# A ring of five half chunks in place of three whole chunks

## The chip, the cores and the metric

The kernel runs on one core of one Trainium2 chip. Time is device microseconds of one launch. Of the kernel before, three timed runs gave a median of 1632.15 us (1629.49 to 1632.25).

## The reference

Two graph layers over N = 8192 nodes with 128 features, in float32. `adj` is an 8192 x 8192 matrix (256 MB), used by both layers.

```
x1  = layernorm(x + 0.9 * (adj @ x) + 0.1 * h)
fc  = x1 @ W + b
d   = rowsum(adj);  s = 1 / (sqrt(d) + 1e-8)
out = layernorm(x1 + (s[:,None] * adj * s[None,:]) @ fc)
```

The second layer needs `fc` of every node, and `fc` of a node needs the first layer's sum over its whole row of `adj`. A block of `adj` whose columns are already known to the second layer can serve both layers in one visit; the others are read twice.

## The kernel before

**Tiling.** The matrix is cut into chunks of 512 rows by 1024 columns (2.1 MB). A chunk lies in SBUF as 128 partitions by 16 groups by 256 columns: partition quarter `a` (32 partitions) holds column quarter `a`, and each of the 16 groups holds 32 rows. So a partition holds 16 KB of a chunk, as 16 pieces of 1 KB. `plan()` writes out the order of the 200 chunk steps; each step is worked in two batches (`PER_CHUNK` = 2), so there are 400 batches, n = 0 to 399, of four column slices each. 56 of the steps are "known": their batches feed two accumulators, one of each layer, with 20 products on TensorE where the other 144 steps, called light below, have 10 a batch. The first 26 steps are light, and the last 32; in between known steps stand alone or in pairs, with one to five light ones between them. In the first 16 steps x comes in as well, a part for every two chunks.

**What a batch does.** VectorE turns the slices by 32 x 32 blocks from `adj_in` to `turned` (line 427); in even batches the fourth slice goes to PSUM, `turned_ps` (line 432), and its low part is made on VectorE in the following batch (line 415). ScalarE casts slices one to three to the high part `high` (lines 579 and 583), GpSimd subtracts to get the low part (line 728), and TensorE multiplies slice zero in float32 (line 880), then the three highs (line 889), and one batch later the three lows (line 901). `turned` has four slots, `high` two. So VectorE may run four batches ahead of TensorE's last step, ScalarE two.

**Loads.** `adj_in` is a ring of three chunks (48 KB a partition). `load_adj(eng, quads, q)` (line 365) loads two quarters of a chunk with two DMAs of 512 KB: SyncE (SP) takes quarters 0 and 1, ScalarE (ACT) quarters 2 and 3, each on its own hardware queue. SP waits until the second batch of chunk q is turned and then issues chunk q + 3. ACT does so behind its cast of that batch, which itself needs the turn, the products two batches back and GpSimd's low part of two batches back. VectorE waits at a chunk's first batch for the slot's semaphore (16 for each of four DMAs).

**The start.** SP's queue gets x part 0, chunk 0, x part 1, chunks 1 and 2, and behind them `w_sb` and `b_sb` (lines 388 and 389). TensorE waits for both of these before its first product. Parts of x (two DMAs of 128 KB on each queue) are issued for every two chunks: ACT issues part c + 1 behind `prepare(c)`, which needs VectorE's sum of part c (line 408), which needs part c landed.

**Side work.** At the end of each row block of the first layer there are transposes, a layer norm, the dense product and a split of `fc`; at the end of one of the second layer a partial sum comes back from memory, is added, normalised and stored. GpSimd issues the DMAs of these. Their places are fixed batch counts behind the end of a block (`due`).

Of the kernel before, what the change touches and what calls it, by code (L numbers as in the profile page):

```python
# [12 lines left out]
P = 128  # L13
QUAD = 32
QUADS = P // QUAD
ROWS = 512
GROUPS = ROWS // QUAD
TILES = ROWS // P
CHUNK = 1024
CCOLS = CHUNK // QUADS  # L20
SLICES = CCOLS // QUAD
BATCH = 4
SPLITS = BATCH - 1
PER_CHUNK = SLICES // BATCH
RING = 3
SLOTS = 4
HIGHS = 2
LN_EPS = 1e-5
# [91 lines left out]
def bass_adj_resnorm(nc, x, adj, h, w, b, out):  # L120
# [5 lines left out]
    LOAD = 16 * QUADS  # L126
# [5 lines left out]
    LOADS = len(steps)  # L132
# [37 lines left out]
    for n, (v, _, k, _) in enumerate(batches):  # L170
        if visits[v][0] == LAST:
            if n == first_batch[v]:
                last_bank[v], bank_before[v] = free.pop(0)
            if n == end_batch[v] - 1:
                free.append((last_bank[v], (LAST, rank[v])))
# [6 lines left out]
    def new_x(n):  # L182

        c = n // (2 * PER_CHUNK) + 1
        return c if n % (2 * PER_CHUNK) == 1 and c < CHUNKS else None

    def by_vector(n):
        return n % 2 == 0

    adj_v = adj.rearrange("(i g h r) c -> i h r g c", g=GROUPS, h=2, r=QUAD)  # L190
# [8 lines left out]
    with ExitStack() as ctx:  # L199
        def sb(name, shape, dt=F32):  # L200
            return ctx.enter_context(nc.sbuf_tensor(name, shape, dt))

        def psum(name, shape):
            return ctx.enter_context(nc.psum_tensor(name, shape, F32))

        def sem(name):
            return ctx.enter_context(nc.semaphore(name))
# [13 lines left out]
        turned = [nc.alloc_sbuf_tensor_at(f"turned{t}", [P, BATCH, ROWS], F32, offset=at + y_bytes + t * slot_bytes)  # L221
                  for t in range(SLOTS)]
        low = [nc.alloc_sbuf_tensor_at(f"low{t}", [P, BATCH, ROWS], F32R, offset=at + y_bytes + t * slot_bytes)
               for t in range(SLOTS)]

        adj_in = sb("adj_in", [P, RING, GROUPS, CCOLS])
        high = sb("high", [P, HIGHS, SPLITS, ROWS], F32R)
        x_full = sb("x_full", [P, CHUNKS * FULLS, F])
        x_split = nc.alloc_sbuf_tensor_at("x_split", [P, CHUNKS * PER_CHUNK * SPLITS, 2, F], F32R, offset=x_at)
# [28 lines left out]
        turned_ps = psum("turned_ps", [P, ROWS])  # L258
# [34 lines left out]

        adj_loaded = [sem(f"adj_loaded{s}") for s in range(RING)]
        x_loaded = [sem(f"x_loaded{c}") for c in range(CHUNKS)]
# [13 lines left out]
        turned_ready = sem("turned_ready")  # L309
        turned_ps_ready = sem("turned_ps_ready")  # L310
# [45 lines left out]
        out_stored = [sem(f"out_stored{t}") for t in range(2)]  # L356
        out_stored_sp = [sem(f"out_stored_sp{t}") for t in range(2)]

        def load_adj(eng, quads, q):
            v, c, _ = steps[q]  # L360
            _, i, half = visits[v]
            slot = q % RING
            for a in quads:
                cols = slice(c * CHUNK + a * CCOLS, c * CHUNK + (a + 1) * CCOLS)
                eng.dma_start(adj_in[a * QUAD:(a + 1) * QUAD, slot, :, :],  # L365
                              adj_v[i, half, :, :, cols]).then_inc(adj_loaded[slot], 16)

        def load_x(eng, quads, c):
            for a in quads:
                eng.dma_start(x_raw[a * QUAD:(a + 1) * QUAD, c, :, :], x_v[c, a]).then_inc(x_loaded[c], 16)  # L370
# [3 lines left out]
        @block.sync  # L374
        def _(sp):
            def store_out(f):
                _, i, half = visits[ended[LAST][f]]
                sp.wait_ge(last_normed_ready, f + 1)
                for a in range(QUADS):
                    sp.dma_start(outt_v[i, half, a],  # L380
                                 last_normed[f % 2][a * QUAD:(a + 1) * QUAD, :, :]).then_inc(out_stored_sp[f % 2], 16)

            load_x(sp, (0, 1), 0)
            load_adj(sp, (0, 1), 0)
            load_x(sp, (0, 1), 1)
            load_adj(sp, (0, 1), 1)
            load_adj(sp, (0, 1), 2)
            sp.dma_start(w_sb[:, :], w).then_inc(const_loaded, 16)
            sp.dma_start(b_sb[:, :], b.rearrange("(a n) -> a n", a=1).to_broadcast((P, F))).then_inc(const_loaded, 16)
            for n in range(TOTAL):  # L390
                if n % PER_CHUNK == PER_CHUNK - 1:
                    q = n // PER_CHUNK + RING
                    if q < LOADS:
                        sp.wait_ge(turned_ready, n + 1)
                        load_adj(sp, (0, 1), q)
                if new_x(n) and new_x(n) + 1 < CHUNKS:
                    load_x(sp, (0, 1), new_x(n) + 1)
            for f in range(BY_SP, BLOCKS):
                store_out(f)
            for t in range(2):  # L400
                sp.wait_ge(out_stored[t], LOAD * (BY_SP // 2))
                sp.wait_ge(out_stored_sp[t], LOAD * ((BLOCKS - BY_SP) // 2))

        @block.vector
        def _(dve):
# [6 lines left out]
            def low_of_psum(n):  # L412
                t = n % SLOTS
                dve.wait_ge(high_ps_ready, n // 2 + 1)
                nc.vector.tensor_tensor(low[t][:, SPLITS, :], turned_ps[:, :],  # L415
                                        high[:, n % HIGHS, SPLITS - 1, :].bitcast(F32),
                                        ALU.subtract).then_inc(low_ps_ready, 1)

            def turn(n):
                q, k, t = n // PER_CHUNK, n % PER_CHUNK, n % SLOTS  # L420
                if k == 0:
                    dve.wait_ge(adj_loaded[q % RING], LOAD * (q // RING + 1))
                if n >= SLOTS:
                    dve.wait_ge(multiplied, n - SLOTS + 1)
                m = SPLITS if by_vector(n) else BATCH
                view = adj_in[:, q % RING, :, :].rearrange("p g (s c) -> p s g c", c=QUAD)
                nc.vector.transpose(turned[t][:, 0:m, :].rearrange("p s (g r) -> p s g r", r=QUAD),  # L427
                                    view[:, k * BATCH:k * BATCH + m, :, :]).then_inc(turned_ready, 1)
                if by_vector(n):
                    if n > 0:  # L430
                        dve.wait_ge(low_ps_ready, n // 2)
                    nc.vector.transpose(turned_ps[:, :].rearrange("p (g r) -> p g r", r=QUAD),  # L432
                                        view[:, k * BATCH + m, :, :]).then_inc(turned_ps_ready, 1)
                else:
                    low_of_psum(n - 1)

# [106 lines left out]
            for n in range(TOTAL):  # L543
                turn(n)
                if new_x(n):
                    sum_x(new_x(n))
                beside(n)
# [4 lines left out]
        def _(act):  # L552
            def prepare(c):
                act.wait_ge(x_summed, c + 1)
                nc.scalar.activation(x_shift[:, c % 2, :], x_sum[:, c % 2, :], ACT.Copy,
                                     scale=-1.0 / F).then_inc(x_shift_ready, 1)
                act.wait_ge(x_shift_ready, c + 1)
                for s in range(SLICES):
                    last = nc.scalar.activation(x_raw[:, c, s, 0:F - 1], x_raw[:, c, s, 0:F - 1], ACT.Identity,  # L559
                                                bias=x_shift[:, c % 2, s:s + 1])  # L560
                last.then_inc(x_shifted, 1)
                act.wait_ge(x_shifted, c + 1)
                act.wait_ge(x_ones, c + 1)
                view = x_raw[:, c, :, :].rearrange("p (k s) f -> p k s f", s=BATCH)
                full, split = x_of(c)
                nc.scalar.copy(full, view[:, :, 0, :]).then_inc(x_full_ready, 1)
                nc.scalar.copy(split[:, :, 0, :].rearrange("p (k s) f -> p k s f", s=SPLITS),  # L567
                               view[:, :, 1:BATCH, :]).then_inc(x_high, 1)
# [122 lines left out]
                    last_normalise(f)  # L691

            load_x(act, (2, 3), 0)
            load_adj(act, (2, 3), 0)
            load_x(act, (2, 3), 1)
            load_adj(act, (2, 3), 1)
            act.wait_ge(eps_ready, 1)
            act.wait_ge(row_ready, 1)
            prepare(0)
            load_adj(act, (2, 3), 2)  # L700
            for n in range(TOTAL):
                heighten(n)
                if n % PER_CHUNK == PER_CHUNK - 1 and n // PER_CHUNK + RING < LOADS:
                    load_adj(act, (2, 3), n // PER_CHUNK + RING)
                if new_x(n):
                    prepare(new_x(n))
                    if new_x(n) + 1 < CHUNKS:
                        load_x(act, (2, 3), new_x(n) + 1)
                beside(n)
# [268 lines left out]
```

## Time and profile before

| | |
|---|---|
| median of three runs | 1632.15 us |
| profiled execution, its own time | 1638.88 us |
| its span, first to last instruction | 1637.1 us |
| mean granted clock of TensorE | 0.993 |
| busy: TensorE, VectorE, ScalarE, GpSimd | 96%, 72%, 46%, 80% |
| moved | 450 MB, 275 GB/s over the span |

Busy shares are over the whole span, and stages differ, so the rows further down cut the span in stretches. "DMA" in such a row is the time in which DMA engines had packets in hand; it stands above 1 in all stretches and does not tell a full rate from a slow one, so the GB/s beside it is what is to be read. "Idle before" names what ended an engine's wait. DMA issues are shown on SPq and ACTq, the sequencers' queues.

### The profile page before, as it was taken

The page shows a single profiled execution, that of the slowest core. Times are in us where ns is not written, and L with a number is a line of the kernel's source. Part 1 is how long each engine was busy: PE and PEld are TensorE (multiplying, and loading weights), DVE is VectorE, ACT ScalarE, POOL GpSimd, SP SyncE. Part 2 cuts the span into 40 slices and gives each one's busy share as a digit, 9 for nine tenths or more (in the row PEclk, how much of TensorE's full clock was granted, in tenths as well). Part 3 has the DMA queues.
Part 4 walks back from the last instruction along what each step waited for, and adds up shares of the span by engine and source line. Part 5 has one row for each costly group of instructions (what it writes and reads, how often), then busy time and mean ns, then how long its engine had stood idle before and what let it go on. Part 6 is the DMA issues. An engine that isn't in the chain of part 4 may idle for free.

```text
span 1637.1 us, 17354 instructions
## 1 busy us (share of the span) xinstructions
PE 1570.5 (96%) x5984; PEld 1100.0 (67%) x5984; DVE 1174.5 (72%) x1353; ACT 756.0 (46%) x1170; POOL 1308.1 (80%) x648
## 2 busy tenths in 40 slices
PE   2989899999999999999999999999999999999997
PEld 1656667777777777777777777767767777676664
DVE  4878788787676666666576768676765776888875
ACT  4665555454444443434353435344433433456656
POOL 5999989888787777767587779687776787799997
PEclk9999999999999999999999999999999999999998
DMA  9999999999999999999999999999999999999994
GB/s 285 311 332 288 298 307 309 294 290 284 266 262 265 249 236 250 226 236 214 237 250 275 305 255 307 253 304 256 264 275 258 257 277 269 297 330 346 329 324 127
DMA packets 443255, 450.10 MB, mean 275 GB/s; under 512 B 17184, under 2 KB 437280, under 8 KB 443168
## 3 DMA queue, kind: packets, MB, share of 16 engines
q1 hardware_dynamic: 218144, 213.02, 51.6%
q10 hardware_dynamic: 215552, 211.84, 50.9%
q0 software_dynamic: 9472, 24.13, 4.9%
q8 instruction: 48, 0.79, 0.2%
q14 instruction: 39, 0.32, 0.1%
HBM read 438.44 MB, written 10.49 MB: 274 GB/s over the span
## 4 chain that ended last, share of the span: by engine, by line
PE 74%; POOL 9%; DMA 9%; DVE 4%; ACT 2%; issue 1%; SPq 1%; POOLq 0%; ACTq 0%; DVEq 0%
PE acc L889 34%; PE acc L880 21%; PE acc L901 17%; POOL low L728 7%; DMA adj_in<-in_adj_dram 5%; DMA x_raw<-in_x_dram 3%; DVE turned L427 2%; POOL out_dram L780 2%; ACT x_raw L559 1%; PE nat L934 1%; DMA b_sb<-in_L_gnn_b_dram 1%; SPq L365 1%; ACT high L579 0%; DVE x_sum L408 0%; PE nat L910 0%
## 5 line engine op out<-in xcount | busy, mean ns | idle before, releaser
L728 POOL TENSOR_TENSOR low<-turned,high 128x1024 fp32r<-128x1024 f32 (+1 forms) x400 | 1172.5, 2951 | 296.1 <-ACT high L579 294.1
L427 DVE STREAM_TRANSPOSE turned<-adj_in 128x1536 f32<-128x1536 f32 (+1 forms) x400 | 814.8, 2037 | 357.3 <-PE acc L901 299.2
L579 ACT CAST high<-turned 128x1024 fp32r<-128x1024 f32 (+1 forms) x400 | 505.8, 1265 | 825.4 <-PE acc L889 520.8
L889 PE MATMUL acc<-high,x_split 128*128 128x512 f32 x1728 | 598.7, 461 | 9.8 <-ACT high L579 9.8
L889 PEld LDWEIGHTS acc<-high,x_split 128*128 128x128 f32 x1728 | 326.5, 190 | 205.4 <-issue 116.9
L889 PE MATMUL acc<-high,y_split 128*128 128x512 f32 x1344 | 429.6, 428 | 0.0
L880 PE MATMUL acc<-turned,x_full 128*128 128x512 f32 x576 | 297.0, 597 | 31.9 <-DMA b_sb<-in_L_gnn_b_dram 29.1
L889 PEld LDWEIGHTS acc<-high,y_split 128*128 128x128 f32 x1344 | 253.0, 188 | 103.4 <-issue 48.6
L901 PE MATMUL acc<-low,x_split 128*128 128x512 f32 x864 | 283.4, 394 | 7.4 <-POOL low L728 7.3
L880 PE MATMUL acc<-turned,y_full 128*128 128x512 f32 x448 | 229.4, 594 | 0.0
L901 PE MATMUL acc<-low,y_split 128*128 128x512 f32 x672 | 226.9, 392 | 2.6 <-POOL low L728 2.5
L901 PEld LDWEIGHTS acc<-low,x_split 128*128 128x128 f32 x864 | 162.0, 189 | 48.3 <-POOL low L728 13.2
L415 DVE TENSOR_TENSOR low<-turned_ps,high 128x512 fp32r<-128x512 f32 x200 | 131.1, 656 | 23.9 <-ACT high L583 23.8
L901 PEld LDWEIGHTS acc<-low,y_split 128*128 128x128 f32 x672 | 125.8, 188 | 32.2 <-POOL low L728 4.6
L880 PEld LDWEIGHTS acc<-turned,x_full 128*128 128x128 f32 x576 | 105.2, 190 | 54.7 <-issue 29.1
L432 DVE STREAM_TRANSPOSE turned_ps<-adj_in 128x512 f32<-128x512 f32 x200 | 136.7, 684 | 0.0
L880 PEld LDWEIGHTS acc<-turned,y_full 128*128 128x128 f32 x448 | 83.3, 189 | 61.6 <-issue 53.8
L583 ACT CAST high<-turned_ps 128x512 fp32r<-128x512 f32 x200 | 115.7, 579 | 0.0
L486 DVE SCALAR_TENSOR_TENSOR nat<-nat,dinv_all,b_sb 128x128 f32<-128x128 f32 x64 | 18.1, 351 | 25.1 <-PE nat L934 25.1
L734 POOL DMA_DIRECT2D h_in<-in_L_gnn_h_dram x64 | 34.9, 553 | 0.4 <-issue 0.4
L734 POOL DMA_DIRECT2D resid<-in_x_dram x64 | 35.1, 555 | 0.0
L719 POOL TENSOR_TENSOR x_split<-x_raw,x_split 128x384 fp32r<-128x384 f32 x16 | 15.8, 1010 | 19.5 <-ACT x_split L567 19.5
(70 smaller groups left out, 474.3 us busy)
## 6 DMA issues: line engine op xcount, KB each, us to landing
adj_in<-in_adj_dram SPq DMA_DIRECT2D x400, 512.0 KB, 9.3
adj_in<-in_adj_dram ACTq DMA_DIRECT2D x400, 512.0 KB, 11.6
part_scratch<-normed POOLq DMA_DIRECT2D x19, 256.0 KB, 7.2
resid<-in_x_dram POOLq DMA_DIRECT2D x64, 64.0 KB, 6.8
h_in<-in_L_gnn_h_dram POOLq DMA_DIRECT2D x64, 64.0 KB, 7.0
part_in<-part_scratch POOLq DMA_DIRECT2D x16, 256.0 KB, 6.7
out_dram<-normed POOLq DMA_DIRECT2D x48, 64.0 KB, 5.6
x_raw<-in_x_dram SPq DMA_DIRECT2D x16, 128.0 KB, 11.1
```

The source lines that it names most:

```text
L415: nc.vector.tensor_tensor(low[t][:, SPLITS, :], turned_ps[:, :], high[:, n % HIGHS, SPLITS - 1, :].bitcast(F32), ALU.subtract).then_inc(lo ...
L427: nc.vector.transpose(turned[t][:, 0:m, :].rearrange("p s (g r) -> p s g r", r=QUAD), view[:, k * BATCH:k * BATCH + m, :, :]).then_inc(tur ...
L432: nc.vector.transpose(turned_ps[:, :].rearrange("p (g r) -> p g r", r=QUAD), view[:, k * BATCH + m, :, :]).then_inc(turned_ps_ready, 1)
L486: last = nc.vector.scalar_tensor_tensor(nat[:, t, :], nat[:, t, :], dinv_all[:, d:d + 1], b_sb[:, :], ALU.mult, ALU.add)
L579: nc.scalar.copy(high[:, n % HIGHS, parts, :], turned[t][:, 1:1 + parts.stop, :]).then_inc(high_ready, 1)
L583: nc.scalar.copy(high[:, n % HIGHS, SPLITS - 1, :], turned_ps[:, :]).then_inc(high_ps_ready, 1)
L728: nc.gpsimd.tensor_tensor(low[t][:, 1:1 + parts.stop, :], turned[t][:, 1:1 + parts.stop, :], high[:, n % HIGHS, parts, :].bitcast(F32), AL ...
L734: pool.dma_start(tile[a * QUAD:(a + 1) * QUAD, :, :], source[i, half, a]).then_inc(loaded, 16)
L780: pool.dma_start(outt_v[i, half, a], last_normed[f % 2][a * QUAD:(a + 1) * QUAD, :, :]).then_inc(out_stored[f % 2], 16)
L880: nc.tensor.matmul(to, full[:, k, :], turned[t][:, 0, :], start=begins_here, stop=False)
L889: last = nc.tensor.matmul(to, split[:, k * SPLITS + s, u, :], high[:, n % HIGHS, s, :], start=False, stop=False)
L901: last = nc.tensor.matmul(to, split[:, k * SPLITS + s, 0, :], low[t][:, 1 + s, :], start=False, stop=ends and s == SPLITS - 1)
```

## The change

The ring holds five half chunks, each of eight groups (8 KB a partition), so 40 KB in place of 48 KB. A half chunk g of chunk q lies at slot (2q + g) mod 5, and each slot has a semaphore. A half is loaded with four DMAs of 256 KB, two on each queue; the pieces stay 1 KB. Both halves of a chunk are needed by each of its batches. At the place where chunk q + 3 was issued, the second half of chunk q + 2 and the first half of chunk q + 3 are issued now; at the start, two and a half chunks are issued in place of three. Where the two halves of a chunk lie at slots 4 and 0 they are not next to each other, and each transpose of this chunk is issued in two pieces of eight groups; that is so at every fifth chunk.

```diff
-RING = 3
+RING = 5
+HALVES = 2
...
-        adj_in = sb("adj_in", [P, RING, GROUPS, CCOLS])
+        adj_in = sb("adj_in", [P, RING * GROUPS // HALVES, CCOLS])
...
-        def load_adj(eng, quads, q):
+        def load_adj(eng, quads, q, g):
...
-            slot = q % RING
+            slot = (HALVES * q + g) % RING
+            rows = GROUPS // HALVES
             for a in quads:
                 cols = slice(c * CHUNK + a * CCOLS, c * CHUNK + (a + 1) * CCOLS)
-                eng.dma_start(adj_in[a * QUAD:(a + 1) * QUAD, slot, :, :],
-                              adj_v[i, half, :, :, cols]).then_inc(adj_loaded[slot], 16)
+                eng.dma_start(adj_in[a * QUAD:(a + 1) * QUAD, slot * rows:(slot + 1) * rows, :],
+                              adj_v[i, half, :, g * rows:(g + 1) * rows, cols]).then_inc(adj_loaded[slot], 16)
...
             load_x(sp, (0, 1), 0)
-            load_adj(sp, (0, 1), 0)
+            load_adj(sp, (0, 1), 0, 0)
+            load_adj(sp, (0, 1), 0, 1)
             load_x(sp, (0, 1), 1)
-            load_adj(sp, (0, 1), 1)
-            load_adj(sp, (0, 1), 2)
+            load_adj(sp, (0, 1), 1, 0)
+            load_adj(sp, (0, 1), 1, 1)
+            load_adj(sp, (0, 1), 2, 0)
             sp.dma_start(w_sb[:, :], w).then_inc(const_loaded, 16)
...
             for n in range(TOTAL):
                 if n % PER_CHUNK == PER_CHUNK - 1:
-                    q = n // PER_CHUNK + RING
-                    if q < LOADS:
-                        sp.wait_ge(turned_ready, n + 1)
-                        load_adj(sp, (0, 1), q)
+                    q = n // PER_CHUNK
+                    sp.wait_ge(turned_ready, n + 1)
+                    if q + 2 < LOADS:
+                        load_adj(sp, (0, 1), q + 2, 1)
+                    if q + 3 < LOADS:
+                        load_adj(sp, (0, 1), q + 3, 0)
...
                 if k == 0:
-                    dve.wait_ge(adj_loaded[q % RING], LOAD * (q // RING + 1))
+                    for u in range(HALVES * q, HALVES * q + HALVES):
+                        dve.wait_ge(adj_loaded[u % RING], LOAD * (u // RING + 1))
...
+                rows, first = GROUPS // HALVES, HALVES * q % RING
+
+                pieces = [(first * rows, 0, GROUPS)] if first + HALVES <= RING else [(first * rows, 0, rows),
+                                                                                      (0, rows, GROUPS)]
+                for start, g0, g1 in pieces:
+                    view = adj_in[:, start:start + g1 - g0, :].rearrange("p g (s c) -> p s g c", c=QUAD)
+                    last = nc.vector.transpose(turned[t][:, 0:m, g0 * QUAD:g1 * QUAD].rearrange("p s (g r) -> p s g r", r=QUAD),
+                                               view[:, k * BATCH:k * BATCH + m, :, :])
+                last.then_inc(turned_ready, 1)
```

The transposes to `turned_ps` are cut in the same way, and ACT's issues are changed as SP's.

## Rows read from the trace of the kernel before

**Rows 1.** the page: busy time by engine, and the adj_in DMA issues.

```profile
PE 1570.5 (96%) x5984; PEld 1100.0 (67%) x5984; DVE 1174.5 (72%) x1353; ACT 756.0 (46%) x1170; POOL 1308.1 (80%) x648
...
adj_in<-in_adj_dram SPq DMA_DIRECT2D x400, 512.0 KB, 9.3
adj_in<-in_adj_dram ACTq DMA_DIRECT2D x400, 512.0 KB, 11.6
```

**Rows 2.** busy time by stretch (us, then each engine's, clock, DMA, GB/s).

```profile
0.00:30.00 30.00, 0.89 (x1) 0.50 (x2) 12.24 (x12) 11.86 (x26) 14.12 (x21) 1.00 1.00 294
30.00:60.00 30.00, 30.00 (x107) 20.81 (x105) 19.68 (x18) 16.68 (x27) 25.09 (x12) 1.00 1.12 281
60.00:130.00 70.00, 60.32 (x206) 39.92 (x205) 57.09 (x49) 47.06 (x82) 65.07 (x30) 0.95 1.12 326
...
150.00:220.00 70.00, 61.91 (x232) 41.10 (x232) 57.75 (x83) 36.49 (x60) 63.30 (x37) 0.98 1.10 298
220.00:1420.00 1200.00, 1200.00 (x4629) 851.89 (x4628) 837.94 (x900) 504.73 (x720) 922.04 (x427) 1.00 1.09 266
...
1440.00:1520.00 80.00, 80.00 (x304) 55.51 (x303) 70.74 (x89) 45.43 (x66) 77.77 (x39) 1.00 1.10 345
1520.00:1610.00 90.00, 83.77 (x311) 53.99 (x310) 72.87 (x130) 57.19 (x116) 89.74 (x63) 1.00 1.07 314
```

**Rows 3.** waits, 1520 to 1614 (us in total, times, longest us).

```profile
PEld acc L901 <- POOL low L728: 11.9, 14, 1.3
```

**Rows 4.** groups of GpSimd by form (busy, mean ns, idle before).

```profile
L728 POOL TENSOR_TENSOR low<-turned,high 128x1536 fp32r<-128x1536 f32 x200 | 700.8, 3504 | 229.1 <-ACT high L579 228.1
L728 POOL TENSOR_TENSOR low<-turned,high 128x1024 fp32r<-128x1024 f32 x200 | 479.7, 2398 | 67.0 <-ACT high L579 66.0
```

**Rows 5.** timeline, VectorE, 1454 to 1475 (start us, us, engine, line, op).

```profile
1460.26 1.78 DVE L427 STREAM_TRANSPOSE turned<-adj_in 128x1536 f32<-128x1536 f32 x1 [0.91 <-DMA adj_in<-in_adj_dram]
...
1462.55 2.27 DVE L427 STREAM_TRANSPOSE turned<-adj_in 128x2048 f32<-128x2048 f32 x1
...
1466.30 1.78 DVE L427 STREAM_TRANSPOSE turned<-adj_in 128x1536 f32<-128x1536 f32 x1 [0.91 <-DMA adj_in<-in_adj_dram]
```

**Rows 6.** waits of the whole run (same columns).

```profile
DVE turned L427 <- DMA adj_in<-in_adj_dram: 52.4, 34, 7.1
```

**Rows 7.** tile adj_in, 128 to 220: idle time ahead of its readers (us, times).

```profile
  DMA adj_in<-in_adj_dram: 15.8, 7
```

**Rows 8.** waits of VectorE, stretch 220 to 1420.

```profile
DVE turned L427 <- DMA adj_in<-in_adj_dram: 17.1, 13, 2.3
```

**Rows 9.** timeline of the start.

```profile
3.93 10.28 SPq L365 DMA_DIRECT2D adj_in<-in_adj_dram  x4
...
17.43 0.62 SPq L389 DMA_DIRECT2D b_sb<-in_L_gnn_b_dram  x1
...
29.11 2.05 PE L880 MATMUL acc<-turned,x_full 128*128 128x512 f32 x2 [29.11 <-DMA b_sb<-in_L_gnn_b_dram]
```

**Rows 10.** timeline, ScalarE, 99 to 123.

```profile
104.82 0.47 ACTq L370 DMA_DIRECT2D x_raw<-in_x_dram  x1
...
106.52 2.81 ACTq L365 DMA_DIRECT2D adj_in<-in_adj_dram  x2
...
113.57 0.86 ACTq L365 DMA_DIRECT2D adj_in<-in_adj_dram  x2
```

**Rows 11.** timeline, VectorE, 99 to 123.

```profile
109.96 2.27 DVE L427 STREAM_TRANSPOSE turned<-adj_in 128x2048 f32<-128x2048 f32 x1
...
115.42 1.22 DVE L408 TENSOR_REDUCE x_sum<-x_raw 128x8 f32<-128x1024 f32 x1 [2.62 <-DMA x_raw<-in_x_dram]
```

**Rows 12.** tile adj_in, 500 to 800: issue to landing.

```profile
DMA to landing us min/median/max: 5.0/9.1/15.9
```

**Rows 13.** timeline, ScalarE, 1454 to 1475.

```profile
1464.95 0.86 ACTq L365 DMA_DIRECT2D adj_in<-in_adj_dram  x2
...
1470.98 1.48 ACT L579 CAST high<-turned 128x1536 fp32r<-128x1536 f32 x1 [1.25 <-DVE turned L427]
```

**Rows 14.** timeline, GpSimd, 1454 to 1472.

```profile
1452.63 19.87 POOL L728 TENSOR_TENSOR low<-turned,high 128x1024 fp32r<-128x1024 f32 x7
```

**Rows 15.** groups of VectorE by form (same columns).

```profile
L427 DVE STREAM_TRANSPOSE turned<-adj_in 128x2048 f32<-128x2048 f32 x200 | 460.0, 2300 | 154.6 <-PE acc L901 154.4
L427 DVE STREAM_TRANSPOSE turned<-adj_in 128x1536 f32<-128x1536 f32 x200 | 354.7, 1774 | 202.8 <-PE acc L901 144.7 <-DMA adj_in<-in_adj_dram 52.4 <-issue 0.3
```

More of the change, by code:

```diff
@@ L425, in turn @@
                 m = SPLITS if by_vector(n) else BATCH
-                view = adj_in[:, q % RING, :, :].rearrange("p g (s c) -> p s g c", c=QUAD)
-                nc.vector.transpose(turned[t][:, 0:m, :].rearrange("p s (g r) -> p s g r", r=QUAD),
-                                    view[:, k * BATCH:k * BATCH + m, :, :]).then_inc(turned_ready, 1)
+                rows, first = GROUPS // HALVES, HALVES * q % RING
[6 more added lines that the diff above has]
+                last.then_inc(turned_ready, 1)
                 if by_vector(n):
@@ L431, in turn @@
                         dve.wait_ge(low_ps_ready, n // 2)
-                    nc.vector.transpose(turned_ps[:, :].rearrange("p (g r) -> p g r", r=QUAD),
-                                        view[:, k * BATCH + m, :, :]).then_inc(turned_ps_ready, 1)
+                    for start, g0, g1 in pieces:
+                        view = adj_in[:, start:start + g1 - g0, :].rearrange("p g (s c) -> p s g c", c=QUAD)
+                        last = nc.vector.transpose(turned_ps[:, g0 * QUAD:g1 * QUAD].rearrange("p (g r) -> p g r", r=QUAD),
+                                                   view[:, k * BATCH + m, :, :])
+                    last.then_inc(turned_ps_ready, 1)
                 else:
@@ L693, in _ @@
             load_x(act, (2, 3), 0)
-            load_adj(act, (2, 3), 0)
+            load_adj(act, (2, 3), 0, 0)
+            load_adj(act, (2, 3), 0, 1)
             load_x(act, (2, 3), 1)
-            load_adj(act, (2, 3), 1)
+            load_adj(act, (2, 3), 1, 0)
+            load_adj(act, (2, 3), 1, 1)
             act.wait_ge(eps_ready, 1)
@@ L699, in _ @@
             prepare(0)
-            load_adj(act, (2, 3), 2)
+            load_adj(act, (2, 3), 2, 0)
             for n in range(TOTAL):
                 heighten(n)
-                if n % PER_CHUNK == PER_CHUNK - 1 and n // PER_CHUNK + RING < LOADS:
-                    load_adj(act, (2, 3), n // PER_CHUNK + RING)
+                if n % PER_CHUNK == PER_CHUNK - 1:
+                    if n // PER_CHUNK + 2 < LOADS:
+                        load_adj(act, (2, 3), n // PER_CHUNK + 2, 1)
+                    if n // PER_CHUNK + 3 < LOADS:
+                        load_adj(act, (2, 3), n // PER_CHUNK + 3, 0)
                 if new_x(n):
```

## The prediction

> **What bounds the kernel now.** I read the page first: TensorE 96% busy, GpSimd 80%, VectorE 72%, and 800 DMAs of 512 KB that land 9.3 us (SP) and 11.6 us (ACT) after their issue [rows 1]. The change touches only loads and VectorE's turns, so it can cost only where a load comes late at TensorE, and the shares over the span do not tell where that is. The stretches do [rows 2]. TensorE has not begun at 30 us; from 30 to 60 it is full while the DMA moves only 281 GB/s; from 60 to 130 it lacks 9.7 us of 70 and from 150 to 220 8.1 us of 70; from 220 to 1420 it is full, 1200 of 1200 us, at 266 GB/s; from 1440 to 1520 it is full, but the DMA runs at 345 GB/s and GpSimd at 77.8 of 80 us; from 1520 to 1610 GpSimd is busy 89.7 of 90 us and TensorE waits for it 14 times [rows 2, 3].
>
> So where all steps are light three limits lie side by side. GpSimd needs 3.50 + 2.40 = 5.90 us a chunk [rows 4]. TensorE shows 304 matmuls in 80 full us, and a light chunk is 22 of them (2 + 6 + 3 a batch): 5.8 us. The DMA needs 2.097 MB / 345 GB/s = 6.08 us, and the trace has that period: two first turns start 6.04 us apart, each 0.91 us late for the load [rows 5]. Each queue carries half of it, 172 GB/s. Where known steps stand between, the DMA has time to spare.
>
> Over the whole run VectorE waits 52.4 us in 34 waits for adj_in [rows 6]. 15.8 us in 7 of these lie at 128 to 220 [rows 7], 17.1 us in 13 at 220 to 1420 [rows 8], where TensorE never feels them: it is full. The depth of the ring hides them. That depth is what the change cuts.
>
> **The change part by part.**
>
> *Lead lost.* The ring holds half a chunk less: 1.049 MB, which at 345 GB/s is 3.04 us of loading done ahead. That is no cost in each chunk; it is paid once each time the work passes from a stretch in which the ring is full to one in which the DMA can't keep up, if the lag then reaches a limiting engine.
>
> *The start.* TensorE's first product, at 29.11 us, waits for b_sb, issued by SP at 17.43 behind five loads of which four DMAs alone held SP for 10.28 us [rows 9]. One half chunk less stands ahead of it on SP's queue: 0.524 MB. At 172 GB/s that is 3.0 us, at the 147 GB/s a queue (half of 294) of the first 30 us [rows 2] 3.6 us; I take 3.3. VectorE and ScalarE have their first batches done by then, so TensorE starts at about 25.8 us. Is it kept? Between 30 and 60 us the DMA moves 281 of 345 GB/s, so it stands still for 5.6 us with a full ring, until VectorE gets a slot of `turned` free. In the changed kernel it takes up again 3.3 us earlier, but from a place 1.049 MB (3.04 us) further back. Where the loads then limit, this leaves 0.3 us: sum -0.3. If they don't limit, it is -3.3 (the bound for a gain).
>
> *The x parts, up to 130 us.* ACT's issue of an x part at 104.82 is followed by the sum of this part at 115.42, which had waited 2.62 us for it [rows 10, 11]: 10.6 us, most of it spent in line behind adj_in. From there it is x landed, sum, `prepare`, next issue. With 0.52 MB less ahead on its queue a part lands up to 3 us earlier. But the DMA is at 326 GB/s here [rows 2]; two chunks and a part of x are 4.72 MB, 14.5 us at this rate and 13.7 at 345. So at best 0.8 us for each of some five pairs, -4; at worst nothing. I take -1, nearer to nothing, as the lines are nearly full already.
>
> *Gaps in a queue.* A queue must never run dry where the loads limit. Reading off the margin: 5.0 us is the quickest landing of 0.524 MB [rows 12], 3.0 us of it at 172 GB/s, so 2.0 us pass around the data. In the stretch of [rows 5] a chunk's last piece lands as its turn starts, and the second turn ends 4.56 us later (1460.26 to 1462.55 + 2.27), when SP issues; ACT follows 0.13 us later, 1464.95 against 1464.82 [rows 13]. Call the landing of chunk q + 1 time 0, that of q + 2 then is at 6.08. In the changed kernel its queue has one more half behind that, till 9.1; the next is issued at 4.6 and flows from 6.6. Margin 2.5 us (before: 5.6). Where ACT's cast waits for GpSimd it issues later: at 113.57, with the turn ended at 109.96 + 2.27 = 112.23, so 1.34 us [rows 10, 11]. That still fits; a turn pushed back by a sum of x (1.22 us) on top of it does not quite. So a gap is the exception. Over the some 15 light chunks between 128 and 220, where TensorE really idles, the bounds are 0 and 1 us a chunk (15.8 us, the waits there doubled [rows 7]); I take 2 us.
>
> *Stretch 220 to 1420.* Each of the 13 waits could grow by 3.04 us, from 2.3 at the longest [rows 8] to 5.3. Known: TensorE covers 2.3 us wholly. VectorE runs up to four batches ahead and ScalarE two, and a light batch is 2.9 us, so the cover is nearer to 5 us. Bounds 0 and 13 x 3.04 = 40 us; I take 1.
>
> *The last light stretch.* Here I expect the real cost. Up to 1472 the loads press: GpSimd runs 19.87 us without a gap from 1452.63 and ends its seventh at 1472.50 [rows 14]; the cast that its next needs starts at 1470.98 and ends at 1472.46 [rows 13]. Its slack is 0.04 us. A load that comes 3.04 us later in that line makes GpSimd wait nearly as long, and from there it is GpSimd that sets the end (89.7 of 90 us). +3.0 (bounds 0, if it has slack again by 1520, and 6, if gaps come on top).
>
> *Cut transposes.* At 40 of 200 chunks three transposes become six: 120 more instructions on VectorE. 2300 ns for four slices and 1774 for three [rows 15] leave 526 a slice and 1774 - 3 x 526 = 196 ns fixed, so at most 24 us in all, 0.6 us a chunk of five. VectorE is busy 70.7 of 80 us even at its fullest [rows 2], so it covers them by idling less; two lie between a landing and a cast in a stretch in which the loads limit, and may add 0.3 us once. +0.3 (0 to 3). The second wait on a semaphore in each chunk and the additional issues (ACT takes 0.86 us for two beside a cast of 1.48 us; four then are 1.7 us, 0.2 beyond the cast, and ACT idles 1.25 us at such a place [rows 13]) I cost at nothing; SP only waits.
>
> *Size of a DMA.* The pieces stay 1 KB. The x parts, 128 KB a DMA, run among adj_in at 326 GB/s, against 345 without them [rows 2], so a loss of rate of at most 5%. The Trainium skill (DMA: Bandwidth & Descriptors, section Bandwidth) advises batches of at least 1 MiB and gives some 2 us fixed for each DMA; this speaks against halving. Here the 2.0 us above agrees, but at 512 KB the trace already has 345 GB/s, as several DMAs are under way at once. By that page alone (2.0 + 0.26 MB / 436 GB/s = 2.6 us in place of 3.2 us a DMA, one after the other) the loads would take 1.6 times as long; this estimate is not in the sum.
>
> Sum: -0.3 - 1 + 2 + 1 + 3.0 + 0.3 = +5.0 us. The profiled execution took 1638.88 us, 6.7 more than the median; carried over as a difference, the time is 1632.15 + 5.0 = 1637.2 us.
>
> **Rivals.**
>
> *No change.* The gain at the start is kept, as nothing limits between 130 and 150 us, and it pays for the last stretch: -3.3 + 3.3 = 0, 1632 us. For it: TensorE is full from 30 to 60. Against it: its 8.1 us idle from 150 to 220.
>
> *Faster: x comes sooner.* The parts of x leave the line behind adj_in: -4, with the start kept -3.3, and +3.0 at the end: -4.3 us, 1628 us. It decides if the stretch from 60 to 130 shows 340 GB/s or more and TensorE idles there 5 us or less. Against it: 326 GB/s is 94% of the most seen.
>
> *Loads at a lower rate, or gaps in each chunk.* 5% less rate in the light stretches: 6.08 becomes 6.4 us, 0.3 us for 26 + 13 chunks, +12 on top of 5: +17 us, 1649 us. For it: the margin falls from 5.6 to 2.5 us, and ACT's wait for GpSimd eats of it. Against: 512 KB loads show no such loss.
>
> **How the numbers follow.** Forecast 0.38; no change 0.32; faster 0.15; lower rate 0.15. A measurement of this kernel tells about 0.2%, 3.3 us, from no change; so faster means under 1628.9, slower over 1635.4. The forecast holds 1633.5 to 1642; a small part of it lies within 0.2%, and so does a part of the faster case. Chances: faster 0.14, same 0.35, slower 0.51. The range, 1629 to 1649, takes in most of each rival.
>
> **What would show it.** Right: the first product at 25 to 26.5 us; 60 to 130 with about the same idle time of TensorE; VectorE's waits for adj_in clearly above 52 us, at 220 to 1420 by more than half without a gap in TensorE of over 1 to 2 us; a gap of GpSimd of 2 to 3 us between 1440 and 1500, and nothing else lost behind it. Wrong: if GpSimd has no gap there, the lead was not what it lived on; if the stretch from 1440 to 1520 shows under 335 GB/s at a period over 6.2 us, the rate fell; if TensorE idles beyond 3 us at 220 to 1420, its cover was smaller than I took it to be.

## The result, and the profile after

The changed kernel takes 1651.07 us (median of four, 1648.6 to 1656.65) against 1632.2: ratio 1.0118, 95% interval 1.0105 to 1.0132, so 19 us slower. The direction was as forecast; the size was forecast as 5 us, and the time lies above the range (1629 to 1649).

The page of the changed kernel, the lines that answer to [rows 1]:

```profile
PE 1581.2 (96%) x5984; PEld 1094.3 (66%) x5984; DVE 1171.1 (71%) x1473; ACT 758.8 (46%) x1170; POOL 1308.7 (79%) x648
...
adj_in<-in_adj_dram SPq DMA_DIRECT2D x800, 256.0 KB, 7.6
adj_in<-in_adj_dram ACTq DMA_DIRECT2D x800, 256.0 KB, 9.0
```

The shares hardly move; the loads are twice as many and land sooner, since each is half the size and less stands in line. To find the 19 us one needs stretches, and a fair trace to compare with. The one of before on which the prediction rests took 6.7 us more than the median. So the kernel before was traced once more (the first experiment below): 1631.62 us, span 1629.8. Its stretches, with the columns of [rows 2]:

```profile
0.00:30.00 30.00, 2.22 (x3) 1.18 (x4) 12.24 (x12) 11.85 (x26) 13.34 (x19) 1.00 1.02 300
30.00:60.00 30.00, 28.74 (x105) 19.70 (x103) 20.18 (x18) 17.19 (x29) 27.18 (x14) 1.00 1.12 285
60.00:130.00 70.00, 61.33 (x201) 40.95 (x202) 56.06 (x49) 45.90 (x81) 62.99 (x29) 0.90 1.12 320
130.00:150.00 20.00, 20.00 (x80) 14.38 (x79) 14.93 (x12) 11.32 (x21) 19.01 (x7) 1.00 1.11 299
150.00:220.00 70.00, 64.97 (x254) 44.27 (x253) 63.23 (x86) 38.43 (x64) 67.88 (x38) 1.00 1.10 321
220.00:1420.00 1200.00, 1200.00 (x4631) 851.86 (x4630) 839.05 (x901) 506.38 (x725) 923.07 (x427) 1.00 1.09 266
1420.00:1440.00 20.00, 19.85 (x80) 14.10 (x79) 18.26 (x22) 11.80 (x15) 17.99 (x8) 1.00 1.10 347
1440.00:1520.00 80.00, 78.45 (x296) 53.41 (x296) 69.54 (x97) 45.83 (x74) 78.12 (x42) 1.00 1.10 348
```

And those of the changed kernel, span 1648.8:

```profile
0.00:30.00 30.00, 5.12 (x9) 3.15 (x10) 12.23 (x12) 12.23 (x27) 14.83 (x22) 1.00 1.01 300
30.00:60.00 30.00, 28.00 (x101) 18.32 (x99) 21.60 (x23) 19.83 (x35) 26.19 (x12) 1.00 1.12 270
60.00:130.00 70.00, 62.87 (x216) 40.27 (x216) 54.56 (x53) 44.20 (x74) 65.51 (x30) 0.98 1.12 320
130.00:150.00 20.00, 18.52 (x66) 10.97 (x64) 15.24 (x15) 10.58 (x20) 16.31 (x6) 1.00 1.11 309
150.00:220.00 70.00, 60.59 (x225) 39.66 (x225) 57.13 (x85) 36.36 (x61) 61.71 (x36) 0.98 1.09 283
220.00:1420.00 1200.00, 1198.47 (x4618) 849.29 (x4617) 833.21 (x975) 503.83 (x716) 918.46 (x426) 1.00 1.10 265
1420.00:1440.00 20.00, 17.25 (x62) 11.46 (x61) 15.57 (x26) 10.00 (x15) 15.68 (x7) 0.91 1.09 308
1440.00:1520.00 80.00, 77.89 (x283) 50.08 (x282) 64.60 (x89) 41.45 (x59) 71.53 (x32) 1.00 1.10 317
```

The counts behind TensorE's busy time are matmuls, and both kernels do the same ones in the same order; added up, they say how far each has come, better than busy time does (a matmul that waits amid others counts as busy). A matmul is 78.45 / 296 = 0.265 us.

| at | before, again | changed | changed is ahead by |
|---|---|---|---|
| 130 us | 309 | 326 | 17 matmuls, 4.5 us |
| 150 us | 389 | 392 | 3, 0.8 us |
| 220 us | 643 | 617 | -26, -6.9 us |
| 1420 us | 5274 | 5235 | -39, -10.3 us |
| 1520 us | 5650 | 5580 | -70, -18.6 us |

So 11.4 us go between 130 and 220, 3.4 in the next 1200, 8.3 between 1420 and 1520, and the start gives 4.5. Single traces scatter in the first of these: at 220 us five traces with the full depth stand at 624 to 647 matmuls (both traces of before, size alone, cuts alone, early weights), the changed kernel at 617 and the run with depth alone at 613, so the 11.4 us may be several us less. The last stretch is firmer: from 1420 to 1520 the same five do 370 to 382 matmuls, the other two 345 and 350. In both light stretches the loads run slower: 283 GB/s against 321, and 317 against 348. That is a rate, lost at every chunk.

How a chunk loses is seen in the last one. First the kernel before (second trace), VectorE and then ScalarE's queue:

```profile
1452.20 1.78 DVE L427 STREAM_TRANSPOSE turned<-adj_in 128x1536 f32<-128x1536 f32 x1 [0.93 <-DMA adj_in<-in_adj_dram]
...
1458.22 1.78 DVE L427 STREAM_TRANSPOSE turned<-adj_in 128x1536 f32<-128x1536 f32 x1 [0.89 <-DMA adj_in<-in_adj_dram]
...
1464.24 1.78 DVE L427 STREAM_TRANSPOSE turned<-adj_in 128x1536 f32<-128x1536 f32 x1 [0.88 <-DMA adj_in<-in_adj_dram]
```

```profile
1450.82 0.86 ACTq L365 DMA_DIRECT2D adj_in<-in_adj_dram  x2
...
1468.94 0.86 ACTq L365 DMA_DIRECT2D adj_in<-in_adj_dram  x2
```

The loads issued at 1450.82 are turned from 1464.24, three chunks on: 13.4 us, and with 4.7 us of turns to the issue at 1468.94 18.1 us for three chunks, 6.0 a chunk. Now the changed kernel, in the same order, and then the landing of the two loads that ScalarE issued at 1462.2 and 1462.7:

```profile
1463.60 1.84 DVE L440 STREAM_TRANSPOSE turned<-adj_in 128x768 f32<-128x768 f32 x2 [1.32 <-issue]
...
1470.26 1.78 DVE L440 STREAM_TRANSPOSE turned<-adj_in 128x1536 f32<-128x1536 f32 x1 [1.33 <-issue]
```

```profile
1461.83 1.82 ACTq L368 DMA_DIRECT2D adj_in<-in_adj_dram  x4
...
1468.48 1.83 ACTq L368 DMA_DIRECT2D adj_in<-in_adj_dram  x4
```

```profile
DMA to landing us min/median/max: 8.0/8.2/8.3
```

The one of 1462.2 completes the second half of chunk q + 2, lands 8.0 us later and is turned at once, at 1470.26 ("issue" is the second of the two semaphore waits now, behind the first; VectorE has both, 119.5 us as a wait for the DMA and 94.2 us as "issue", against 39.7 for both in the second trace of before). 8.4 us from issue to turn and 4.7 to the next issue are 13.1 us, now for two chunks: 6.6 a chunk, where GpSimd needs 5.9 and TensorE 5.8.

The 8.4 us are not a queue that has run empty. Of the four loads that ScalarE issued from 1461.83, the last lands 10.3 us after its issue at 1463.2, and the next four are issued from 1468.48. What falls is the rate with loads under way. The two queues (packets, MB, share of 16 engines; q1 is SP's, q10 ScalarE's) in 2 us of the kernel before (second trace, 1459 to 1461) and then in 2 us of the changed one (1465 to 1467):

```profile
q10 hardware_dynamic: 348, 0.35, 55.2%
q1 hardware_dynamic: 348, 0.35, 55.0%
```

```profile
q1 hardware_dynamic: 295, 0.28, 56.4%
q10 hardware_dynamic: 285, 0.28, 54.9%
```

Before, both move 170 to 180 GB/s in every us from 1450 to 1470. In the changed kernel both move some 170 for 3 to 4 us, then both together fall to 120 to 160 for 2 to 3 us, once for each time that loads are issued (1458 to 1460, 1465 to 1468, 1471 to 1474).

### The profile page after: what moved, and what is told of

It is laid out like the page before. It is cut to its first block, busy times and chain, and to the rows that moved or that the text cites. A ratio compares the mean times of both kernels' runs of the same rounds, so it can differ in the third digit from the quotient of the medians.

```text
span 1648.8 us, 18277 instructions
## 1 busy us (share of the span) xinstructions
PE 1581.2 (96%) x5984; PEld 1094.3 (66%) x5984; DVE 1171.1 (71%) x1473; ACT 758.8 (46%) x1170; POOL 1308.7 (79%) x648
## 4 chain that ended last, share of the span: by engine, by line
PE 71%; DMA 11%; POOL 8%; DVE 5%; issue 2%; ACT 2%; SPq 1%; ACTq 0%; POOLq 0%; DVEq 0%
PE acc L911 33%; PE acc L902 20%; PE acc L923 16%; DMA adj_in<-in_adj_dram 10%; POOL low L750 6%; DVE turned L440 4%; POOL out_dram L802 1%; ACT high L596 1%; DMA b_sb<-in_L_gnn_b_dram 1%; PE nat L956 1%; SPq L368 0%; DVE turned_ps L448 0%; PE nat L932 0%; PE side L950 0%; POOL part_in L796 0%
## 5 line engine op out<-in xcount | busy, mean ns | idle before, releaser
L911 PE MATMUL acc<-high,x_split 128*128 128x512 f32 x1728 | 589.0, 455 | 3.8 <-ACT high L596 3.4
L911 PE MATMUL acc<-high,y_split 128*128 128x512 f32 x1344 | 423.8, 424 | 1.1 <-ACT high L596 0.8
L448 DVE STREAM_TRANSPOSE turned_ps<-adj_in 128x512 f32<-128x512 f32 (+1 forms) x240 | 139.2, 595 | 0.0
L635 ACT ACTIVATE normed<-nat,shift,scale 128x128 f32<-128x128 f32 x64 | 24.1, 457 | 15.6 <-issue 15.6
```

The costliest lines, as they stand in the source:

```text
L448: last = nc.vector.transpose(turned_ps[:, g0 * QUAD:g1 * QUAD].rearrange("p (g r) -> p g r", r=QUAD), view[:, k * BATCH + m, :, :])
L635: last = nc.scalar.activation(normed[:, t, :], nat[:, t, :], ACT.Identity, bias=shift[:, t:t + 1], scale=scale[:, t:t + 1])
L911: last = nc.tensor.matmul(to, split[:, k * SPLITS + s, u, :], high[:, n % HIGHS, s, :], start=False, stop=False)
```

## Experiments

Theory 1 was the depth of the ring (each queue too shortly ahead), theory 2 the smaller loads, theory 3 the cut transposes.

**A second trace of the kernel before**, unchanged.

> The kernel before, unchanged: a second trace of it, since the profiled execution on record stands 6.7 us above its median while the changed kernel's stands near its own. Every theory expects a span of 1630 to 1634 us here; the stretch in which the 5 to 7 us go shows how far the two traces on record can be compared.

1631.62 us. The first trace lost some 5 us between 150 and 220 us (254 matmuls here, 232 there [rows 2]) and 3 to 4 at 1420 to 1440 (80 matmuls here, 66 there), and won some of it back elsewhere. The light stretches differ so much from run to run that an 11 us loss in one of them is not read from one pair of traces alone; the runs below bear on it.

**Depth alone.** Ring, loads and transposes of before; the issue is held back by half a chunk a queue.

```diff
-                        load_adj(sp, (0, 1), q)
+                    if q + 2 < LOADS:
+                        load_adj(sp, (1,), q + 2)
+                    if q + 3 < LOADS:
+                        load_adj(sp, (0,), q + 3)
```

(ScalarE's likewise with quarters 3 and 2.)

> Three whole chunks in the ring and loads of 512 KB as before, no cut transpose; only the issue is held back: where chunk q + 3 was issued, one of each queue's two loads of chunk q + 2 and one of chunk q + 3 are issued. So each queue is ahead by two and a half chunks at most, as in the changed kernel. Theory 1, the depth: 1646 to 1654 us, the loss of the change nearly whole, and 315 to 325 GB/s in the last light stretch. Theory 2, the smaller loads: 1630 to 1636 us, 345 GB/s. Theory 3, the cut transposes: 1630 to 1636 us.

1650.04 us, ratio 1.0108 (1.0081 to 1.0135): the whole loss. Its stretch 1440 to 1520, where the changed kernel had 283 matmuls and 317 GB/s:

```profile
1440.00:1520.00 80.00, 77.43 (x280) 49.82 (x279) 64.86 (x83) 41.85 (x62) 71.89 (x32) 1.00 1.10 315
```

**Size alone.** Six half chunks, `RING = 6`, both halves of chunk q + 3 issued together.

> The changed kernel with six half chunks in place of five and both halves of chunk q + 3 issued together: loads of 256 KB as changed, depth of three chunks as before, and no chunk is split in the ring, so no cut transpose. Theory 1, the depth: 1630 to 1636 us. Theory 2, the smaller loads: 1645 to 1655 us with under 330 GB/s in the last light stretch. Theory 3: 1630 to 1636 us.

1631.83 us, 1.0000 (0.9986 to 1.0015), and the rate of before:

```profile
1440.00:1520.00 80.00, 80.00 (x306) 55.35 (x304) 70.34 (x90) 46.50 (x71) 79.04 (x42) 1.00 1.10 348
```

**Cuts alone.**

```diff
+                pieces = [(0, GROUPS // 2), (GROUPS // 2, GROUPS)] if q % 5 == 2 else [(0, GROUPS)]
```

> The kernel before with the transposes of every fifth chunk issued in two pieces, as in the changed kernel; ring and loads unchanged. Theories 1 and 2: 1631 to 1635 us (VectorE busy some 10 us more, hidden). Theory 3, the cuts (each delays ScalarE and the next issue of loads at its chunk): 1640 us or more.

1632.04 us, 0.999 (0.9976 to 1.0005). Theories 2 and 3 fall; what 256 KB loads and 120 more transposes cost is within 0.15 to 0.25% of the time. It is the depth. What follows asks how a shorter line loses rate.

**One queue held back at a time**, as in the run on depth, on ScalarE's queue or on SP's only.

> As the run that only held back the depth, but on ScalarE's queue alone: it is ahead by two and a half chunks, SP's by three. The traces show SP's first packet about 1 us after an issue into an empty queue and ScalarE's 2.4 to 5 us after. Theory L, that the late start of ScalarE's loads uses up the margin: most of the loss, 1643 to 1650 us. Theory R, that only the sum of what is under way counts: half of the loss, 1638 to 1642 us.

> The same on SP's queue alone: SP's is ahead by two and a half chunks, ScalarE's by three. Theory L: little lost, 1631 to 1637 us. Theory R: half of the loss, 1638 to 1642 us.

ScalarE's: 1654.19 us, 1.0123 (1.0076 to 1.017), 308 GB/s at 1440 to 1520. SP's: 1642.28 us, 1.0052 (1.0031 to 1.0073), 322 GB/s. The first goes with theory L and lies above its figures, the second lies at the upper end of theory R's. Together they would be 33 us, where holding back both queues cost 18. So the two halves don't add, and neither theory has it.

**Early release.** The changed kernel; the last turn of each chunk is made in two pieces, and the second half of chunk q + 2, which takes the slot that the first piece has read, is issued then; by ScalarE ahead of its cast.

```diff
+                    if k == PER_CHUNK - 1 and g0 == 0:
+                        last.then_inc(first_read, 1)
...
+                    if q + 2 < LOADS:
+                        sp.wait_ge(first_read, q + 1)
+                        load_adj(sp, (0, 1), q + 2, 1)
```

> The changed kernel (five half chunks), with the last turn of every chunk issued in two pieces, and the second half of chunk q + 2 issued as soon as the first piece has read its slot, some 1.1 us earlier than in the changed kernel, by ScalarE ahead of its cast. If the loss comes from queues that run short because issue and need lie too close (theories L and R), the 1.1 us give a good part back: 1638 to 1645 us, with 325 to 335 GB/s in the last light stretch against 317. If it is the lead itself, paid once for each stretch, nothing comes back: 1650 to 1653 us (40 more cuts cost nothing, as the run with cuts alone showed).

1635.63 us, 1.0014 (0.9991 to 1.0038): 15 of the 19 us come back with 1.2 us of earlier issue, more than expected. A lead lost once would not come back so. It is the time from issue to need that counts, and it is paid at each chunk. (The edit also cuts the issue of four loads into two groups and takes ScalarE's first group out from behind its cast; no run tells these parts from the 1.2 us.)

```profile
1440.00:1520.00 80.00, 77.91 (x292) 51.98 (x291) 66.47 (x102) 44.03 (x68) 74.59 (x40) 1.00 1.10 330
```

**ScalarE's issue first**, ahead of its cast, in the changed kernel.

```diff
+                    act.wait_ge(turned_ready, n + 1)
                     if n // PER_CHUNK + 2 < LOADS:
                         load_adj(act, (2, 3), n // PER_CHUNK + 2, 1)
                     if n // PER_CHUNK + 3 < LOADS:
                         load_adj(act, (2, 3), n // PER_CHUNK + 3, 0)
+                heighten(n)
```

> The changed kernel with ScalarE's loads issued ahead of its cast, once the turn is done (SP's as before): its issue no longer waits for GpSimd and TensorE, and is 0.1 to 3 us earlier. If the early release won its time by this part, 1636 to 1642 us; if it won it by the 1.1 us of the first piece, 1647 to 1652 us.

1657.68 us, 1.0147 (1.0119 to 1.0174), outside both. The run does not tell what it was made for: four issues take 1.8 us of ScalarE (the 1.82 above), which now stand ahead of the cast. Its waits show that:

```profile
ACT high L596 <- issue: 222.1, 66, 6.0
```

**SP later**, in the changed kernel, when ScalarE's cast is done; and the same with three whole chunks.

```diff
-                    sp.wait_ge(turned_ready, n + 1)
+                    sp.wait_ge(high_ready, n + 1)
```

> The changed kernel with SP's loads issued when ScalarE's cast of that batch is done in place of when the turn is done, at least 1.6 us later; ScalarE's as in the changed kernel, now without SP's just ahead of them. If what counts is the time from each queue's issue to the need, SP's margin goes too: 1658 us or more. If ScalarE's loads are late because SP's issue stands in front of them, they come sooner now and the sum is 1645 to 1651 us.

> The kernel before (three whole chunks) with SP's loads issued when ScalarE's cast is done, as in the run that cost 194 us with five half chunks. If the loss is a loop from issue over landing and turn to the next issue, paid once in two chunks there and once in three chunks here, and here with 3 us more in hand: 1645 to 1690 us, well under half of the 194. If a late issue costs the same at any depth: 1800 us or more.

1826.15 us with five halves, 1.1141 (1.1094 to 1.1187); 1655.82 with three chunks, 1.0134 (1.0104 to 1.0164). The same delay costs 175 us on top of the changed kernel's 1651.07 and 24 us on top of the kernel before, some seven times as much with the shorter line: depth is what a late issue is paid from. But 175 us is more than a delay of some 1.6 us (the cast's 1.48 us and the issue) accounts for. The changed kernel's loop counts it once in two chunks, so it would be 0.8 us for each of the 144 light chunks, an estimate of 115 us. Where the cast itself waits, the delay is longer, and that may be a part of the rest. The next two runs show that something else got slower as well.

**Early release on one queue only.**

> The early release of before with SP's loads back at the usual place: only ScalarE issues its two loads of the second half behind the first piece of the last turn, ahead of its cast. If ScalarE's queue is the one that comes last: nearly the whole gain of the early release, 1636 to 1641 us. If both queues count alike: half, 1641 to 1646 us.

> The early release with ScalarE's loads back behind its cast: only SP issues early. If ScalarE's queue comes last: nothing gained, 1648 to 1653 us. If both count alike: 1641 to 1646 us.

ScalarE's only: 1674.77 us, 1.0257 (1.0223 to 1.0292). SP's only: 1736.13 us, 1.0605 (1.055 to 1.0661). Each issues some loads sooner than the changed kernel and none by intent later, and is 24 and 85 us slower than it; together they give 15 us back. Both expectations were off: the queues are not independent. The DMA queues of the run with SP's early release only, first at 149.5 to 151.5 us, then at 153 to 156 (packets, MB, share of 16 engines):

```profile
q10 hardware_dynamic: 436, 0.42, 95.7%
q1 hardware_dynamic: 102, 0.09, 18.1%
```

```profile
q1 hardware_dynamic: 561, 0.54, 93.8%
q10 hardware_dynamic: 108, 0.10, 17.6%
```

q1 is SP's queue, q10 ScalarE's. They run in turns: one at 180 to 210 GB/s, the other all but still, 220 to 256 GB/s together, where the kernel before has 345 in its last light stretch from both at once. The stretches 1440 to 1520 in one line: 317 GB/s changed, 330 both early, 289 ScalarE's only, 267 SP's only, 249 SP late.

How often this happens can be counted: windows of 2 us in which one of the two queues moved at least twice what the other did.

| | 130 to 220 us, of 45 | 1440 to 1520 us, of 40 |
|---|---|---|
| before, first and second trace | 6 and 4 | 0 and 1 |
| changed | 8 | 0 |
| depth alone | 11 | 3 |
| early release, ScalarE's only | 11 | 2 |
| early release, SP's only | 26 | 20 |
| SP late, five halves | 26 | 20 |

So the turns account for much of what the runs with one queue early or late lose, and for none of what the changed kernel loses in its last light stretch: there the queues stay in step, and both slow down together (the rows at 1465 to 1467 above). The kernel before has turns too where its loads have time to spare: with SP's loads issued at 717.7 us and ScalarE's at 719.88, the queues at 719 to 722 (first trace) show

```profile
q1 hardware_dynamic: 553, 0.56, 98.0%
q10 hardware_dynamic: 10, 0.01, 0.8%
```

**Can it be had faster?** Four kernels with the full depth: w_sb and b_sb issued behind chunk 0; ScalarE's loads ahead of its cast in the kernel before; six half chunks with the early release; and the last with the early weights.

> The kernel before with w_sb and b_sb issued behind chunk 0 on SP's queue in place of behind chunk 2, so that TensorE can begin at some 17 us in place of 28. My prediction's step, that a head start of TensorE is lost where the loads limit: no more is kept than the standstill of the DMA between 30 and 60 us, 0 to 6 us, so 1626 to 1632 us. The rival, that the head start stays: 1621 to 1623 us.

> The kernel before with ScalarE's loads issued ahead of its cast, once the turn is done. If its lateness costs something even with three chunks: 1624 to 1629 us. If three chunks are deep enough: 1630 to 1634 us.

> Six half chunks (48 KB, the depth of before) with the early release: the last turn of a chunk in two pieces, the first half of chunk q + 3 issued behind the first piece and ahead of ScalarE's cast, the second half at the usual place. If the issue's lateness costs the kernel before something too, it is faster than before: 1624 to 1629 us. If three chunks are deep enough, 1630 to 1634 us.

> Six half chunks with the early release, and w_sb and b_sb issued behind chunk 0. The early weights alone gave some 2 us, unclear: if the head start is kept where the loads keep up, 1622 to 1627 us; if not, 1628 us as without.

In this order: 1629.68 us, 0.9987 (0.996 to 1.0013), not told from no change; 1629.14, 0.9977 (0.9964 to 0.9989); 1628.37, 0.9962 (0.9945 to 0.9979); 1626.09, 0.9962 (0.9947 to 0.9977). The second beats the kernel before by 0.2%, the last two by 0.4%. The early weights let TensorE do 35 matmuls by 30 us in place of 3, and nearly none of it lasts.

## Why the prediction was wrong in size

- **What bounds the kernel, and where a late load is felt:** held. The losses lie in the two light stretches, and 1200 us between lose 3.4 us.
- **The start:** the first product came at 24.89 us (25.8 forecast; 27.78 in the second trace of before). The step that this head start is lost to the loads held as well, but later than said: 4.5 us ahead at 130 us, 0.8 at 150.
- **x parts, -1:** 60 to 130 us gained 216 - 201 = 15 matmuls, 4 us, in part the head start's, and 10 matmuls against the first trace. No run has this term alone.
- **"That is no cost in each chunk; it is paid once":** the step that failed, with the next. Lead paid once could cost 3.04 us in a stretch; 11.4 (with the head start's 4.5) and 8.3 went.
- **"Margin 2.5 us ... a gap is the exception":** the term of 2 us that should have been some 16, the 19 us less the 3 of the other terms. I took a queue to run at its full 172 GB/s as long as something stands in it, and the fixed 2.0 us from the quickest landing seen. By that working the second half lands 7.5 us after its issue, in time for a period of 6.08. Measured: 8.0 us, 8.4 to the turn, and at 1465 to 1467 each queue moved 0.28 MB in 2 us, 140 GB/s, with loads under way. One us in a loop of 13 is all it takes, as the loop counts for two chunks now and for three before. The working used rows of a ring full by 2 to 3 chunks for one that is not.
- **220 to 1420, +1:** 3.4 us, from single light runs; TensorE shows 1.5 us idle. The size was off by 2.4 us.
- **The last stretch, +3.3:** right in place (GpSimd busy 71.5 in place of 78.1 of 80 us), mis-sized at 8.3 us for the reason above. Behind 1520 nothing more was lost, as forecast.
- **Cuts, +0.3, and size, 0:** not contradicted, each by a run of its own that tells 0.15 to 0.25%. The advice of the Trainium skill (DMA: Bandwidth & Descriptors, section Bandwidth) to batch to 1 MiB did not decide here: 256 KB and 512 KB are alike at 348 GB/s, with some 13 and 8 loads under way (estimates: median landing 10.0 and 11.8 us after the issue, 8 and 4 loads in each 6.04 us). The 2.0 us fixed that the prediction names beside this advice are what the page has for loads issued from GpSimd; those here are issued by SP and ScalarE.
- **The rival "lower rate, or gaps in each chunk", 1649 us, 0.15:** it came nearest. Its evidence, ScalarE's waits for GpSimd, I had; its price I had as 5% of rate, measured 9 to 12%. It should have had the larger chance.

What stays open: why both queues slow down together when less stands in line. That they do is shown, by the run with depth alone and by the rows at 1465 to 1467; what in the line the rate hangs on is not. The queues falling out of step is no part of the loss in the last light stretch (0 of 40 windows). Between 130 and 220 us, where ScalarE's issue follows SP's by 0.1 us at most chunks and by over 2 us at two (163.0 and 165.16, 179.3 and 181.62), it is a small part: 2 to 4 windows more than before, at some 220 GB/s where the others have 280, an estimate of 1 to 2 us. The release runs show that issuing the two queues' loads at different times costs; no run changed it alone while the loop stayed the same. Why the queues then run in turns, the traces do not show.

## What to carry to other kernels

Work a ring out as a loop: from the issue of a load over its landing and the use of its slot to the next issue, divided by the number of chunks that the loop spans. Where that comes out above the chunk's own time on the engine that limits (here 6.6 us against 5.9), the ring costs rate at every chunk and not lead once. The issue-to-use time changes with the length of the line, so one read from the deeper ring does not serve: by such rows this prediction had 7.5 us where 8.4 were measured. Where two queues load one chunk, issue on both at the same moment, as long as the issuing itself does not hold up an engine of the chain (ScalarE's four issues ahead of its cast cost more than they gave). Release a slot piece by piece where the reader can tell the pieces apart: with 40 KB that won back 15 of 19 us, with 48 KB 0.4% over the kernel before.

## What the runs showed of the hardware

One hardware queue alone moved 180 to 210 GB/s here, and with both at once the core moved 345 to 348, so out of step (220 to 256 GB/s) a quarter to over a third is lost. With less in line both queues fell from some 170 GB/s each to between 120 and 160 for 2 to 3 us of every 6 to 7, with loads under way. The Trainium skill (DMA: Bandwidth & Descriptors, section Issuing engines are not separate DMA queues) holds that issuing from several engines saves only the time of issuing; this case's traces don't agree: with both queues' loads in the same 16 engines, 95.7% and 18.1% in turns gave 256 GB/s and less, against 348. What the traces don't tell apart is the queue and its target: each load writes 32 partitions, SP's loads write partitions 0 to 63 and ScalarE's 64 to 127, so the limit of one queue alone may be that of its partitions. Twice the number of loads at half the size changed nothing in rate or time (1.0000, 0.9986 to 1.0015).
